# Two DMA queues instead of one, means in the edge weights, early index copies, and z added on TensorE, in a graph network kernel

## The chip, the cores and the metric

The kernel runs on one core of one Trainium2 chip. The metric is the device time of one execution in microseconds (us); lower is better. An engine of the core has its own queue of instructions and works it off in order: TensorE (PE in the profile, PEld for its weight loads), VectorE (DVE), ScalarE (ACT), GpSimd (POOL) and the sync engine (SP). Transfers are started by an instruction in one of these queues and run on 16 DMA engines. The queues meet through semaphores.

## The reference, cut to what matters

Node features x (50000 x 128), 25000 edges sorted by their destination, one weight u per edge. Two spline convolutions, a residual layer norm, an edge and node MLP, a second residual layer norm:

```python
def spline_conv(x, src, dst, u, W, root, bias):
    h = jnp.einsum('nd,kdo->kno', x, W)
    msg = (1.0 - u)[:, None] * h[0][src] + u[:, None] * h[1][src]
    agg = jax.ops.segment_sum(msg, dst, num_segments=n)
    cnt = jax.ops.segment_sum(jnp.ones_like(u), dst, num_segments=n)
    agg = agg / jnp.maximum(cnt, 1.0)[:, None]
    return agg + x @ root + bias

def _L1_gnn_ref(x, edge_index, edge_attr, u, batch, W1a, b1a, W1b, b1b, W2a, b2a, W2b, b2b):
    h = jnp.concatenate([x[row], edge_attr], axis=1)
    h = jax.nn.relu(h @ W1a + b1a) @ W1b + b1b
    agg = segment_sum(h, col) / jnp.maximum(cnt, 1.0)[:, None]
    h2 = jnp.concatenate([x, agg, u[batch]], axis=1)
    return jax.nn.relu(h2 @ W2a + b2a) @ W2b + b2b

x = _layernorm(x + _L0(x))     # two spline_conv, one behind the other
x = _layernorm(x + _L1(x))
```

## The kernel before

Nodes are worked in 98 groups of 512 (four tiles of 128), edges in 98 groups of 256 (two of 128). A setup sorts out which rows of the message table hold the edges of which node tile (`start_row`), and lays the sources, weights and inverse counts of the edges into SBUF (`src_all`, `u_all`, `omu_all` = 1 - u, `ends_all`). Then three passes follow, each a block of its own, with a barrier between them:

- Pass one (`first_phase`): per edge group the rows of x are gathered, transposed, multiplied by both W1 matrices and mixed by u into messages, which are stored in DRAM. Per node group x is loaded, four windows of the message table are loaded, and x1 = x @ root1 + means + b1 is made on TensorE; the means are a product of the windows with a one-hot of the destinations that carries the inverse counts. x1 is stored, and z = x + x1 @ root2 is stored.
- Pass two (`second_phase`): the same for the edges with W2 and rows of x1. Per node group z and the windows are loaded, the means and b2 are summed in PSUM (bank 6 or 7), VectorE adds z into `val` (L1007), takes moments (L675, L682), ACT norms out of `val` (L711), and y is stored.
- Pass three (`third_phase`): the MLPs, the second norm, the output.

In all three `run_steps` writes, for each engine, a step that handles edge group g and node group n = g - LAG (8 or 9); the steps of 24 groups are laid out, the rest run in a loop of eight steps. A step's order on an engine is the order of the code; `g.back(2)` is the group two before. GpSimd's step is `gather`: a copy of the 256 source numbers into `src_now` (L578), a wait for that copy, two indirect DMAs (L582). SP's step in pass one is: message store (L592), load of x (L633), four window loads (L617), stores of x1 and z (L642); in pass two the message store, the load of z, four windows and the store of y. Every fourth group SP also loads sixteen window starts into registers ahead of its windows. A window load waits for the messages that it reads and for its buffer; a node load waits for its buffer of eight; stores wait for their data. ACT's step in pass one is the first part of the messages (L556), the copy of x1 (L900), two copies of transposes (L905, L548) and the bias (L912); in pass two L556, the deviation (L691), L548 and the norm (L711). The one-hot (L649) is four operations on VectorE with two per-partition operands, `rel_all` and `inv_all`.

There is a second path (`sum_messages`) for edge lists that the windows can't serve; it isn't taken with these inputs.

Of the kernel before, what the change touches and what calls it, by code (L numbers as in the profile page):

```python
# [80 lines left out]
def build(nc, x, src, dst, edge_attr, edge_weight, W1, root1, b1, W2, root2, b2,  # L81
# [33 lines left out]
    with ctx:  # L115
# [73 lines left out]
        src_all = sb("src_all", [P, G, V], I32)  # L189
# [32 lines left out]
        src_now = sb("src_now", [P, 4, V], I32)  # L222
# [66 lines left out]
        with nc.Block() as block:  # L289
# [108 lines left out]
            def _(dve):  # L398
# [7 lines left out]
                dve.memset(start_row[:, :], 0)  # L406
                dve.wait_ge(s_ld, 16 * LISTS)
# [39 lines left out]
                dve.tensor_copy(src_all[:, :, :].rearrange("p g v -> p v g"), by_tile[:, 0, :, :])  # L447
# [31 lines left out]

                dve.wait_ge(s_whi, 1)  # L480
# [22 lines left out]
        class ConvEdges:  # L503
# [14 lines left out]
            def gather(self, pool, g, top):  # L518
                if g.real():
                    if g.follows(4):  # L520
                        pool.wait_ge(self.s_T, g.back(4).done(1))
                    gather_rows(pool, g, top, self.table, self.s_idx, self.s_got, self.s_go)

# [26 lines left out]
            def first_part(self, act, g):  # L550
                if g.real():
# [3 lines left out]
                    for v in range(V):  # L555
                        a = act.activation(part0[:, g.slot(2), v, :], bank[1 + g.slot(2)][:, v * 2 * D:v * 2 * D + D], ACT.Copy,  # L556
                                           scale=at_group(omu_all, g)[:, v:v + 1])
                    a.then_inc(self.s_t0, 1)

            def mixed(self, dve, g):  # L560
                if g.real():
# [5 lines left out]
                    for v in range(V):  # L567
                        d = dve.scalar_tensor_tensor(out=self.buffer[:, g.slot(4), v, 0:D],  # L568
                                                     in0=bank[1 + g.slot(2)][:, v * 2 * D + D:(v + 1) * 2 * D],
                                                     scalar=at_group(u_all, g)[:, v:v + 1], in1=part0[:, g.slot(2), v, :],  # L570
# [5 lines left out]

        def gather_rows(pool, g, top, table, s_idx, s_got, s_go):
            pool.tensor_copy(src_now[:, g.slot(4), :], at_group(src_all, g)).then_inc(s_idx, 1)  # L578
            pool.wait_ge(s_idx, g.done(1))
            pool.sem_inc(s_go, 1)  # L580
            for v in range(V):
                pool.indirect_dma_start(erows[:, g.slot(4), v, :], None, table,  # L582
                                        IndirectOffsetOnAxis(ap=src_now[:, g.slot(4), v:v + 1], axis=0),
# [60 lines left out]
        def make_onehot(dve, n, iota, s_oh, s_ag):  # L644

            if n.follows(2):
                dve.wait_ge(s_ag, n.back(2).done(1))
            for t in range(U):
# [8 lines left out]
        class Norm:  # L657


            def __init__(self, name):  # L660
                self.s_v = sem(name + "_value_ready")
# [42 lines left out]
            def apply(self, act, n, s_put):  # L704
                if n.real():
# [4 lines left out]
                    for t in range(U):  # L710
                        a = act.activation(done[:, k, t, :], val[:, k, t, :], ACT.Identity, bias=nmr[:, k, t:t + 1], scale=rstd[:, k, t:t + 1])  # L711
# [7 lines left out]
        def sum_messages(table):  # L719
# [7 lines left out]
            counts = window1[:, 2, 1, 0:U]  # L727

            def node_group(number, first):
                with nc.Block() as block:  # L730
# [24 lines left out]
                    def _(dve):  # L755
# [20 lines left out]
                        dve.reciprocal(window1[:, 1, :, INV], counts).then_inc(s_all, 1)  # L776
# [497 lines left out]
```

## Time and profile before

| | us |
|---|---|
| runs, median of 3 (lowest to highest) | 1929.51 (1925.2 to 1931.81) |
| profiled execution, its time | 1931.77 |
| its span, first to last instruction | 1929.9 |
| busy: TensorE / VectorE / ScalarE / GpSimd | 1621.6 / 1206.2 / 1046.0 / 808.2 |
| mean granted TensorE clock (1 is 2.4 GHz) | 0.947 |

Pass one runs from about 48 to 575 us of the span, pass two from 580 to 1045, pass three from 1050 to the end. Matmuls are pipelined and their ends are modelled, so a busy TensorE isn't TensorE at its peak. The granted clock is a mean over the stretch, between two levels, 2.4 GHz (1.00) and 1.2 GHz (0.50). The DMA share is the mean busy share of the 16 DMA engines. In a timeline an operation that is repeated back to back stands as one line with its count; a bracket at its end names the idle time of the engine before it and what ended it. Transfers that an engine starts stand under its queue (SPq).

### The profile page before, as it was taken

The numbers are of one execution on the slowest core, as the hardware profiler recorded it, in microseconds if no ns is written. First come the engines' busy times: TensorE is split into PE (matmuls) and PEld (weight loads), VectorE is DVE, ScalarE is ACT, GpSimd is POOL, SyncE is SP. The second block draws the span as 40 slices with busy tenths as digits, with TensorE's granted clock in tenths as the row PEclk, the third lists the DMA queues.
The fourth block names the chain that finished last, engine by engine and source line by source line (L and its number), as shares of the span: only waits on it lengthen the run. The fifth ranks groups of instructions, "written<-read, shape, count | busy, mean of one in ns | idle before, by whom it ended". The sixth has DMA issues, their size and how long they took to land. (4 is left out here: it accounts for less than half of the span.)

```text
span 1929.9 us, 45422 instructions
## 1 busy us (share of the span) xinstructions
PE 1621.6 (84%) x11022; PEld 1460.2 (76%) x11022; DVE 1206.2 (63%) x4467; ACT 1046.0 (54%) x2555; POOL 808.2 (42%) x1196
## 2 busy tenths in 40 slices
PE   2599899999966666666663999999999999999997
PEld 1399888888864555555453899999999999999986
DVE  4266555555643977887884466666666666666666
ACT  0255555555532755565653455656656565665655
POOL 0664444454306644554521644343433434344311
PEclk9999999999985988888885999999999999999999
DMA  1488888888864888888885644444444444444431
GB/s 45 117 254 266 253 262 259 263 267 257 265 221 136 250 227 233 233 235 233 234 229 150 172 118 145 134 140 136 135 141 129 143 135 138 134 135 140 132 117 61
DMA packets 422885, 350.79 MB, mean 182 GB/s; under 512 B 46740, under 2 KB 350550, under 8 KB 422774
## 3 DMA queue, kind: packets, MB, share of 16 engines
q1 hardware_dynamic: 400646, 309.49, 53.1%
q0 software_dynamic: 18816, 38.57, 8.1%
q10 hardware_dynamic: 3312, 1.51, 0.3%
q8 instruction: 37, 0.61, 0.1%
q14 instruction: 74, 0.61, 0.1%
HBM read 207.83 MB, written 141.56 MB: 181 GB/s over the span
## 5 line engine op out<-in xcount | busy, mean ns | idle before, releaser
L649 DVE TENSOR_SCALAR onehot<-node_iota_u,rel_all,inv_all 128x128 f32<-128x128 f32 x784 | 222.3, 348 | 163.2 <-POOL inv_all L845 159.1
L711 ACT ACTIVATE done<-val,nmr,rstd 128x128 f32<-128x128 f32 x784 | 321.8, 490 | 0.8 <-DMA y_tab<-done 0.6
L1089 POOL TENSOR_TENSOR node_in<-node_in,b2b_bc 128x512 f32<-128x512 f32 x98 | 126.4, 1290 | 405.4 <-PE bank L1114 405.4
L582 POOL DMA_INDIRECT erows<-in_x_dram,src_now x196 | 201.0, 1026 | 113.6 <-POOL src_now L578 78.6
L582 POOL DMA_INDIRECT erows<-y_tab,src_now x196 | 199.7, 1019 | 111.6 <-POOL src_now L578 79.9
L582 POOL DMA_INDIRECT erows<-x_tab,src_now x196 | 198.4, 1012 | 111.5 <-POOL src_now L578 78.7
L539 PE MATMUL bank<-w,rowsT 128*128 128x256 f32 x784 | 236.7, 431 | 0.0
L556 ACT ACTIVATE part<-bank,omu_all 128x128 f32<-128x128 f32 x392 | 122.7, 364 | 207.4 <-PE bank L539 207.1
L691 ACT ACTIVATE std<-mv,eps 128x4 f32<-128x4 f32 x196 | 58.1, 296 | 296.6 <-DVE mv L682 296.6
L568 DVE SCALAR_TENSOR_TENSOR mess<-bank,u_all,part 128x128 f32<-128x128 f32 x392 | 118.4, 343 | 110.9 <-ACT part L556 110.9
L675 DVE BATCH_NORM_STATS2 stats<-val 128x6 f32<-128x128 f32 x784 | 170.3, 280 | 3.4
L979 PE MATMUL bank<-b_rows,ones 128*128 128x512 bf16 x98 | 41.8, 427 | 151.3 <-DMA window<-messages 132.9
L539 PEld LDWEIGHTS bank<-w,rowsT 128*128 128x128 f32 x784 | 156.9, 222 | 15.7
L1227 DVE TENSOR_TENSOR aggT_lo<-bank,aggT_hi 128x512 fp32r<-128x512 f32 x98 | 67.8, 692 | 149.8 <-ACT aggT_hi L1191 149.8
L1211 DVE TENSOR_TENSOR edgeT_lo<-bank,edgeT_hi 128x512 fp32r<-128x512 f32 x98 | 67.8, 692 | 145.6 <-ACT edgeT_hi L1174 145.6
L1162 PE MATMUL bank<-w2b,node_hid 128*128 128x128 f32 x784 | 151.3, 275 | 1.0 <-DVE val L1223 1.0
L1163 PE MATMUL bank<-w2b,node_hid 128*128 128x128 f32 x784 | 151.6, 275 | 0.0
L578 POOL COPY src_now<-src_all 128x2 int32 (+1 forms) x294 | 56.4, 192 | 206.0 <-issue 123.6
L979 PEld LDWEIGHTS bank<-b_rows,ones 128*128 128x128 bf16 x98 | 9.6, 98 | 174.7 <-issue 78.5
L1162 PEld LDWEIGHTS bank<-w2b,node_hid 128*128 128x128 f32 x784 | 126.1, 191 | 8.9 <-ACT node_hid L1199 1.1
L981 PEld LDWEIGHTS bank<-window,onehot 128*128 128x128 f32 x784 | 126.0, 229 | 3.9
L530 PE MATMUL bank<-ident,erows 128*128 128x128 f32 x392 | 83.1, 297 | 53.1 <-DMA erows<-in_x_dram,src_now 29.9
(168 smaller groups left out, 4436.1 us busy)
## 6 DMA issues: line engine op xcount, KB each, us to landing
window<-messages SPq DMA_DIRECT2D x784, 64.0 KB
window<-messages SPq DMA_DIRECT2D x392, 65.0 KB
node_in<-in_x_dram SPq DMA_DIRECT2D x98, 256.0 KB
x_tab<-val SPq DMA_DIRECT2D x98, 256.0 KB, 2.9
z_tab<-done SPq DMA_DIRECT2D x98, 256.0 KB
node_in<-z_tab SPq DMA_DIRECT2D x98, 256.0 KB, 3.4
y_tab<-done SPq DMA_DIRECT2D x98, 256.0 KB
node_in<-y_tab SPq DMA_DIRECT2D x98, 256.0 KB
```

What stands on the lines that cost most here:

```text
L530: mm = pe.transpose(bank[0][:, v * P:(v + 1) * P], erows[:, g.slot(4), v, :], ident[:, :])
L539: mm = pe.matmul(bank[1 + g.slot(2)][:, v * 2 * D:(v + 1) * 2 * D], rowsT[:, g.slot(2), v * P:(v + 1) * P], self.w[:, :, :].rearrange("p k ...
L556: a = act.activation(part0[:, g.slot(2), v, :], bank[1 + g.slot(2)][:, v * 2 * D:v * 2 * D + D], ACT.Copy, scale=at_group(omu_all, g)[:, v ...
L568: d = dve.scalar_tensor_tensor(out=self.buffer[:, g.slot(4), v, 0:D], in0=bank[1 + g.slot(2)][:, v * 2 * D + D:(v + 1) * 2 * D], scalar=at ...
L582: pool.indirect_dma_start(erows[:, g.slot(4), v, :], None, table, IndirectOffsetOnAxis(ap=src_now[:, g.slot(4), v:v + 1], axis=0), bounds_ ...
L649: d = dve.tensor_scalar(onehot[:, n.slot(2), t, :], iota[:, :], rel_all[:, bass.ds(n.number * U + t, 1)], inv_all[:, bass.ds(n.number * U ...
L675: d = dve.bn_stats(stats[:, k, t, :], val[:, k, t, :])
L711: a = act.activation(done[:, k, t, :], val[:, k, t, :], ACT.Identity, bias=nmr[:, k, t:t + 1], scale=rstd[:, k, t:t + 1])
L981: mm = pe.matmul(tiles(sums)[:, t, :], onehot[:, n.slot(2), t, :], window[:, n.slot(4), t, :], start=False, stop=(t == U - 1))
L1089: pool.tensor_tensor(node_in[:, n.slot(8), :, :], node_in[:, n.slot(8), :, :], b2b_bc[:, :].unsqueeze(1).to_broadcast([P, U, D]), ALU.add) ...
L1162: pe.matmul(tiles(bank[7])[:, u, :], node_hid[:, n2.slot(2), 0, u * P:(u + 1) * P], w2b[:, 0, :], start=True, stop=False)
L1163: mm = pe.matmul(tiles(bank[7])[:, u, :], node_hid[:, n2.slot(2), 1, u * P:(u + 1) * P], w2b[:, 1, :], start=False, stop=True)
```

## The change

1. The stores of x1 and z (pass one), and the load of z and the store of y (pass two), move from SP's queue to ACT's, to the end of ACT's step. SP has no tail of steps for them any more.
2. In passes one and two the mean is no longer taken in the one-hot: two new arrays, `u_mean` and `omu_mean`, are u and 1 - u times the inverse count of the edge's destination, made in the setup, and the messages are mixed with these. The one-hot is then one plain comparison over 512 columns. Pass three keeps the weighted one (`make_weighted_onehot`).
3. The copy of the source numbers (`fetch_sources`) runs one group ahead of its gather, into eight slots instead of four, in all three passes.
4. In pass two TensorE adds z into the PSUM sum by a product with the identity. Sums stand in four banks (4 to 7) instead of two. The moments and the norm read them there; `val` and VectorE's sum go. TensorE's wait for a free bank is on the norm of the group four back, and it waits for the loaded z.
5. The path that isn't taken divides the sums instead of storing inverse counts.

```diff
+        src_all = sb("src_all", [P, G + 1, V], I32)
+        u_mean = sb("u_mean", [P, G, V])
+        omu_mean = sb("omu_mean", [P, G, V])
...
-        src_now = sb("src_now", [P, 4, V], I32)
+        src_now = sb("src_now", [P, 8, V], I32)
...
+                inv_by_tile = bank[6][:, 0:V * G].rearrange("p (v g) -> p v g", v=V)
+                for mean, plain in ((u_mean, u_all), (omu_mean, omu_all)):
+                    dve.tensor_tensor(mean[:, :, :].rearrange("p g v -> p v g"), plain[:, :, :].rearrange("p g v -> p v g"),
+                                      inv_by_tile, ALU.mult)
...
                     gather_rows(pool, g, top, self.table, self.s_idx, self.s_got, self.s_go)
+                fetch_sources(pool, g.back(-1), self.s_idx, self.s_T)
...
-            def first_part(self, act, g):
+            def first_part(self, act, g, weights):
...
-                                           scale=at_group(omu_all, g)[:, v:v + 1])
+                                           scale=at_group(weights, g)[:, v:v + 1])
...
-            def mixed(self, dve, g):
+            def mixed(self, dve, g, weights):
...
+        def fetch_sources(pool, g, s_idx, s_T):
+            if g.real():
+                if g.follows(8):
+                    pool.wait_ge(s_T, g.back(8).done(1))
+                pool.tensor_copy(src_now[:, g.slot(8), :], at_group(src_all, g)).then_inc(s_idx, 1)
+
         def gather_rows(pool, g, top, table, s_idx, s_got, s_go):
-            pool.tensor_copy(src_now[:, g.slot(4), :], at_group(src_all, g)).then_inc(s_idx, 1)
             pool.wait_ge(s_idx, g.done(1))
...
             if n.follows(2):
                 dve.wait_ge(s_ag, n.back(2).done(1))
+            dve.tensor_tensor(onehot[:, n.slot(2), :, :], iota[:, :].unsqueeze(1).to_broadcast([P, U, P]),
+                              rel_all[:, bass.ds(n.number * U, U)].unsqueeze(2).to_broadcast([P, U, P]), ALU.is_equal).then_inc(s_oh, 1)
+
+        def make_weighted_onehot(dve, n, iota, s_oh, s_ag):
...
-                        d = dve.bn_stats(stats[:, k, t, :], val[:, k, t, :])
+                        d = dve.bn_stats(stats[:, k, t, :], self.values[k][:, t, :])
...
-                        a = act.activation(done[:, k, t, :], val[:, k, t, :], ACT.Identity, bias=nmr[:, k, t:t + 1], scale=rstd[:, k, t:t + 1])
+                        a = act.activation(done[:, k, t, :], self.values[k][:, t, :], ACT.Identity, bias=nmr[:, k, t:t + 1], scale=rstd[:, k, t:t + 1])
...
# first_phase, SP
-                            store_nodes(sp, n.back(4), x1_tab, four_nodes, x1, s_x1, s_px1)
-                            store_nodes(sp, n.back(4), z_tab, four_nodes, z, s_z, s_pz)
-                        run_steps(sp, LAG, 4, step, edges, nodes)
+                        run_steps(sp, LAG, 0, step, edges, nodes)
...
# first_phase, ACT
+                            store_nodes(act, n.back(4), x1_tab, four_nodes, x1, s_x1, s_px1)
+                            store_nodes(act, n.back(4), z_tab, four_nodes, z, s_z, s_pz)
+                        run_steps(act, LAG, 4, step, edges, nodes)
...
# second_phase
-            norm = Norm("nodes2")
+            norm = Norm("nodes2", [tiles(bank[4 + k]) for k in range(4)], s_ag)
...
# second_phase, SP
-                            load_nodes(sp, n.back(-3), z_tab, tile_nodes, s_x, (norm.s_v,))
-                            store_nodes(sp, n.back(4), y_tab, tile_nodes, done, norm.s_y, s_put)
...
# second_phase, TensorE
-                                if n.follows(2):
-                                    pe.wait_ge(norm.s_v, n.back(2).done(1))
-                                sums = bank[6 + n.slot(2)]
+                                if n.follows(4):
+                                    pe.wait_ge(norm.s_y, n.back(4).done(1))
+                                sums = bank[4 + n.slot(4)]
                                 pe.matmul(sums[:, :], ones[:, :], b2_rows[:, :, :].rearrange("p u f -> p (u f)"), start=True, stop=False)
+                                pe.wait_ge(s_x[n.slot(8)], n.landed(16, 8))
+                                pe.matmul(sums[:, :], ident[:, :], node_in[:, n.slot(8), :, :].rearrange("p u f -> p (u f)"),
+                                          start=False, stop=False)
...
# second_phase, ACT
                             norm.apply(act, n.back(3), s_put)
+                            load_nodes(act, n.back(-3), z_tab, tile_nodes, s_x, (s_ag,))
+                            store_nodes(act, n.back(4), y_tab, tile_nodes, done, norm.s_y, s_put)
...
# second_phase, VectorE
                             if n1.real():
-                                dve.wait_ge(s_x[n1.slot(8)], n1.landed(16, 8))
-                                if n1.follows(4):
-                                    dve.wait_ge(norm.s_y, n1.back(4).done(1))
-                                dve.wait_ge(s_ag, n1.done(1))
-                                dve.tensor_tensor(val[:, n1.slot(4), :, :], tiles(bank[6 + n1.slot(2)]), node_in[:, n1.slot(8), :, :],
-                                                  ALU.add).then_inc(norm.s_v, 1)
-                            e.mixed(dve, g.back(2))
+                                norm.moments(dve, n1)
+                            e.mixed(dve, g.back(2), u_mean if joined else u_all)
                             norm.scales(dve, n.back(2))
-                            norm.moments(dve, n1)
```

## Rows read from the trace of the kernel before

**Rows 1.** Windows: stretch, its us, busy us by engine, clock, DMA share, GB/s.
```profile
110.00:170.00 60.00, 60.00 (x448) 56.09 (x447) 39.45 (x122) 35.77 (x81) 32.52 (x62) 1.00 0.88 267
200.00:500.00 300.00, 275.17 (x1963) 248.74 (x1964) 174.85 (x536) 158.94 (x356) 149.37 (x297) 1.00 0.86 261
630.00:670.00 40.00, 23.99 (x154) 20.02 (x155) 37.85 (x182) 28.16 (x88) 26.97 (x36) 1.00 0.90 256
700.00:980.00 280.00, 181.70 (x942) 148.52 (x941) 223.28 (x1056) 162.28 (x500) 138.86 (x187) 0.86 0.82 233
1120.00:1800.00 680.00, 680.00 (x5034) 637.99 (x5034) 431.64 (x1491) 417.02 (x948) 271.18 (x314) 1.00 0.46 137
```

The five busy times are those of PE, PEld, DVE, ACT and POOL, each with its count of instructions.

**Rows 2.** Waits of SP's queue, 200 to 500 us: total us, times, longest.
```profile
SPq L642 <- DVE done L923: 3.5, 13, 0.4
```

**Rows 3.** Timeline of SP's queue in pass one: start us, us, issue.
```profile
304.51 0.39 SPq L633 DMA_DIRECT2D node_in<-in_x_dram  x1
...
307.39 0.35 SPq L642 DMA_DIRECT2D x_tab<-val  x1
307.84 0.38 SPq L642 DMA_DIRECT2D z_tab<-done  x1
308.48 0.33 SPq L592 DMA_DIRECT2D messages<-mess  x1
...
344.55 0.36 SPq L633 DMA_DIRECT2D node_in<-in_x_dram  x1
```

**Rows 4.** The same in pass two.
```profile
791.29 0.41 SPq L642 DMA_DIRECT2D y_tab<-done  x1
791.97 0.35 SPq L592 DMA_DIRECT2D messages<-mess  x1
792.51 0.41 SPq L633 DMA_DIRECT2D node_in<-z_tab  x1
793.25 1.93 SPq L617 DMA_DIRECT2D window<-messages  x4
...
827.21 0.41 SPq L642 DMA_DIRECT2D y_tab<-done  x1
```

**Rows 5.** Timeline of TensorE in pass one, one step.
```profile
130.73 0.60 PE L859 MATMUL bank<-ident,node_in 128*128 128x128 f32 x4
...
132.98 1.03 PE L539 MATMUL bank<-w,rowsT 128*128 128x256 f32 x4
...
135.17 0.60 PE L859 MATMUL bank<-ident,node_in 128*128 128x128 f32 x4
```

**Rows 6.** Groups by line: shapes, count, busy us, mean ns, idle before.
```profile
L711 ACT ACTIVATE done<-val,nmr,rstd 128x128 f32<-128x128 f32 x784 | 321.8, 490 | 0.8 <-DMA y_tab<-done 0.6
L556 ACT ACTIVATE part<-bank,omu_all 128x128 f32<-128x128 f32 x392 | 122.7, 364 | 207.4 <-PE bank L539 207.1
L649 DVE TENSOR_SCALAR onehot<-node_iota,rel_all,inv_all 128x128 f32<-128x128 f32 x392 | 107.0, 345 | 2.8 <-issue 2.3 <-PE bank L981 0.3
L1007 DVE TENSOR_TENSOR val<-bank,node_in 128x512 f32<-128x512 f32 x98 | 67.1, 685 | 15.6 <-PE bank L981 15.4
L418 DVE TENSOR_TENSOR same<-dst_f 98x511 f32<-98x511 f32 x1 | 0.7, 684 | 0.0
```

**Rows 7.** Timeline of GpSimd, one turn in pass one's edge-only steps.
```profile
57.34 0.19 POOL L578 COPY src_now<-src_all 128x2 int32<-128x2 int32 x1
58.34 1.02 POOL L582 DMA_INDIRECT erows<-in_x_dram,src_now  x1 [0.81 <-POOL src_now L578]
59.66 1.00 POOL L582 DMA_INDIRECT erows<-in_x_dram,src_now  x1 [0.30 <-issue]
```

**Rows 8.** Windows of 10 us with the highest DMA share of their pass.
```profile
300.00:310.00 10.00, 8.65 (x63) 7.82 (x62) 5.89 (x18) 5.08 (x12) 4.78 (x10) 1.00 0.94 280
660.00:670.00 10.00, 5.18 (x34) 4.33 (x35) 9.31 (x43) 6.89 (x23) 6.67 (x9) 1.00 0.95 275
```

**Rows 9.** Timeline of SP's queue in early pass two: a long issue.
```profile
645.63 1.41 SPq L642 DMA_DIRECT2D y_tab<-done  x1
```

More of the change, by code:

```diff
@@ L522, in gather, with first_gathers @@
                     gather_rows(pool, g, top, self.table, self.s_idx, self.s_got, self.s_go)
+                fetch_sources(pool, g.back(-1), self.s_idx, self.s_T)
+            def first_gathers(self, pool, top):
+                fetch_sources(pool, Group(0, 0, G, EDGES, E), self.s_idx, self.s_T)
+                for n in range(2):
+                    self.gather(pool, Group(0, n, G, EDGES, E), top)
             def transposes(self, pe, g):
@@ L647, in make_onehot @@
                 dve.wait_ge(s_ag, n.back(2).done(1))
+            dve.tensor_tensor(onehot[:, n.slot(2), :, :], iota[:, :].unsqueeze(1).to_broadcast([P, U, P]),
+                              rel_all[:, bass.ds(n.number * U, U)].unsqueeze(2).to_broadcast([P, U, P]), ALU.is_equal).then_inc(s_oh, 1)
+        def make_weighted_onehot(dve, n, iota, s_oh, s_ag):
+            if n.follows(2):
+                dve.wait_ge(s_ag, n.back(2).done(1))
             for t in range(U):
@@ L727, in sum_messages @@
             counts = window1[:, 2, 1, 0:U]
+            shares = window1[:, 2, 2, 0:U]
             def node_group(number, first):
@@ L775, in _ @@
                         dve.wait_ge(s_sum, EDGE_TILES + 2)
-                        dve.reciprocal(window1[:, 1, :, INV], counts).then_inc(s_all, 1)
+                        dve.reciprocal(shares, counts).then_inc(s_sum, 1)
+                        dve.wait_ge(s_sum, EDGE_TILES + 3)
+                        for u in range(U):
+                            dve.tensor_scalar(window1[:, 1, u, 0:D], window1[:, 1, u, 0:D], shares[:, u:u + 1], None, ALU.mult)
+                        dve.memset(window1[:, 1, :, INV], 1.0).then_inc(s_all, 1)
                 for s in summing:
@@ L846, in _ @@
                         if edges:
[L847 to L848 removed]
+                            e.first_gathers(pool, top)
                         run_steps(pool, LAG, 0, step, edges, nodes)
@@ L993, in step @@
                             norm.apply(act, n.back(3), s_put)
-                        run_steps(act, LAG, 3, step, edges, nodes)
+                            load_nodes(act, n.back(-3), z_tab, tile_nodes, s_x, (s_ag,))
+                            store_nodes(act, n.back(4), y_tab, tile_nodes, done, norm.s_y, s_put)
+                        run_steps(act, LAG, 4, step, edges, nodes)
+                        if nodes:
+                            all_stored(act, s_put, 4)
                     @block.vector
@@ L1043, in third_phase @@
             s_o = sem("nodes3_output_products")
-            norm = Norm("nodes3")
+            norm = Norm("nodes3", [val[:, k, :, :] for k in range(4)], sem("nodes3_value_ready"))
             LAG = 9
@@ L1082, in gather @@
                                 gather_rows(pool, g, top, y_tab, s_idx, s_got, s_go)
+                            fetch_sources(pool, g.back(-1), s_idx, s_eT)
                         def step(g, n):
```

37 lines of the change are left out of this document (16 added, 21 removed).

## The prediction

> **What bounds the kernel now.** I read three views: the windows by stage, the waits, and the sync engine's (SP's) queue in order of time. The windows show three regimes [rows 1]. In pass three (1120 to 1800 us) TensorE is busy in all of the 680 us, and the diff leaves its work there alone. In pass one TensorE is busy for 60.00 of 60 us from 110 to 170, but for 275 of 300 from 200 to 500. In pass two no compute engine is full (700 to 980: VectorE 223 of 280, TensorE 182, ScalarE 162), and the 16 DMA engines stand at 0.82, as they stand at 0.86 in pass one. An engine that is full early and no longer so later lives on a lead that something slower uses up.
>
> That something is SP's queue. In 300 us of pass one it waits for 3.5 us in all [rows 2], and in 700 to 980 the same view has no row for it: it issues without a pause. In pass one [rows 3] eight turns, from one node load to the eighth after it, take 344.55 - 304.51 = 40.04 us, 5.00 us a step. In pass two [rows 4] eight turns between y stores take 827.21 - 791.29 = 35.92 us, 4.49 us a step. An issue takes 0.35 to 0.41 us, four windows 1.93 us, and some 0.2 us of register work stand between two issues. So both passes go at the pace at which one queue can issue. Two pitches, 5.00 and 4.49, are what the change can move.
>
> **The change part by part.** *Two stores leave SP in pass one.* x1 (0.35) and z (0.38), the 0.10 between them and one gap of 0.2 are 1.03 us, so SP's step falls from 5.00 to 3.97 [rows 3]. *The y store and the z load leave it in pass two:* 0.41 and 0.41 with gaps of 0.27 and 0.19 [rows 4], 1.28; I count 1.2, and SP's step falls to 3.3.
>
> They go to ScalarE's (ACT's) queue. ACT is busy 158.9 / 60 = 2.65 us a step in pass one (300 us at 5.00 are 60 steps) and 162.3 / 62.4 = 2.60 in pass two [rows 1]. No row shows ACT issuing beside its compute work. Lower end: nothing, where the issue runs while ACT's datapath still works; upper end: all of it, two issues of 0.41 with 0.2 each, 1.2 us, which makes 3.85 and 3.8. Both ends are under what follows, so I take the upper one. What is queued behind ACT's new waits is the next group's first part of the messages (L556), and for it the mix on VectorE and the message store. The waits ask for z of the group four back, the product of the group five back, and ACT's own result of a step ago, all at least a step old. The stores' cover is ACT's idle time; without it they would cost up to 1.2 us of ACT a step.
>
> *TensorE adds z in pass two.* A 512-column fp32 identity product is not in the trace. The nearest row is L539: two products of 256 columns, in all the same columns, start at 132.98 and take 1.03 us at full clock, with the end modelled [rows 5]. I take 0.9; at half clock it would be 1.8. VectorE's 223.3 us from 700 to 980 are 3.58 a step (280 / 4.49 = 62.4 steps), so its 37.9 us from 630 to 670 are 10.6 steps; TensorE has 24.0 us there, 2.3 us a step, at a granted clock of 1.00 [rows 1]; with z 3.2 us. Of its new waits, that on the loaded z stands in front of the window products and of L539, but z is loaded three groups ahead. The one on the norm four groups back replaces one on VectorE's sum two groups back, and that norm ends about where the next step's sums start: no stall at a step above 3.3.
>
> *VectorE* loses the sum L1007 (685 ns) and makes the one-hot in one comparison of 512 instead of four of 128 (345 ns each) [rows 6]. A comparison of that width, out of SBUF, takes 684 ns (L418). At worst the broadcast operands eat the gain. Its 3.58 us a step in pass two come to about 2.5. The moments now read PSUM: L1007 with a PSUM operand takes as long as L418 without, so I take 0; bounds are 0.1 us either way. The norm on ACT (L711, 490 ns from SBUF) may gain: the nearest row from PSUM, with one pointer operand less, has 364 ns (L556). I take 0, the other end is a gain of 4 x 0.126 = 0.5 us a step. VectorE and ACT do not set the step after the change, so neither end moves the sum.
>
> *Index copies a step early.* GpSimd's turn is copy 0.19, a gap of 0.81 up to the first gather, 1.02, a gap of 0.30, 1.00: 3.32 us [rows 7]. With the copy a step old I let the first gap become like the second: 0.5 us less. Its new wait, for the transposes seven groups back, is met, since the gather ahead of it asked for later ones. In the full steps GpSimd is hidden (149 of 300 us [rows 1]); its turn counts only while edges run alone, some eight steps at the head of each pass, 24 steps x 0.5 = 12 us. If TensorE is late there instead, nothing.
>
> *Means in the weights* put two products of 196 columns and a small fill into the setup, ahead of everything; against L418 (511 columns, 684 ns [rows 6]) that is 0.8 us more, at most 1.4.
>
> **What is late next.** Pass one: TensorE's own step with nothing to wait for is 135.17 - 130.73 = 4.44 us [rows 5]; SP has 3.97, ACT 3.85, and the DMA engines work 5.00 x 0.86 = 4.30 us a step. They were never seen full: the highest shares of a 10 us stretch are 0.94 in pass one and 0.95 in pass two [rows 8]. At 0.94 the step is 4.30 / 0.94 = 4.57 us, above TensorE's 4.44. Pass two: the DMA engines work 4.49 x 0.82 = 3.68 us, at 0.95 that is 3.88 us; ACT 3.8, SP 3.3, TensorE 3.2, VectorE 2.5. So I forecast 4.57 and 3.88, with the DMA engines as the new bound of both.
>
> Sum, in the profiled run (1931.8 us, span 1929.9). Of a pass's 98 groups I leave out four in pass one while it fills, and fourteen in pass two for the fill and the last eight, where TensorE runs at low clock and pays z in full. Pass one 94 x 0.43 = 40; pass two 84 x 0.61 = 51; heads 12; setup -1: 102 us. 1931.8 - 102 = 1829.8. The median of the runs, 1929.5, is 2.3 under the profiled run, so 1827 us.
>
> **The rivals.** *Transfers are no limit.* The share is a mean of what packets took, and two queues may move more at the same share. Then TensorE sets pass one (4.44) and SP pass two (3.3, if ACT hides its issues): 94 x 0.56 + 84 x 1.19 + 11 = 164, 1765 us. For it: TensorE was full for 60 us at a share of 0.88 [rows 1]. Against: such a step in pass two would need a share above 1.
>
> *Transfers are the limit already.* In the stretches where the passes lived on their lead the DMA engines moved 267 GB/s against 261, and 256 against 233 [rows 1], and there an issue on SP once took 1.41 instead of 0.42 us [rows 9], as if the queue below were full. If those rates are all there is, the steps become 5.00 x 261 / 267 = 4.89 and 4.49 x 233 / 256 = 4.09: 94 x 0.11 + 84 x 0.40 + 11 = 55, 1874 us. The Trainium skill ("DMA: Bandwidth & Descriptors", section "Issuing engines are not separate DMA queues") speaks for this one: transfers started from several engines run on the same 16 DMA engines, and sharing the start saves only the sequencer's issue time, "which is usually small relative to the DMA itself". By that rule this case holds; the trace agrees on the shared engines, but its rows have the issue time as the whole step, so the rule's "small" is not met here.
>
> *Slower.* ACT's issues cannot be hidden and stretch under load, and as ACT is in order, the next part of the messages and the norm wait behind each. It decides from (5.00 - 2.65) / 2 - 0.2 = 0.98 us an issue in pass one and 0.75 in pass two. At the 1.41 us seen once [rows 9], ACT's step would be 2.65 + 2 x 1.61 = 5.87 and 5.82: 94 x 0.87 + 84 x 1.33 - 11 = 183 us more, 2112 us. Against: 1.41 is a single row, most are at 0.41.
>
> *It does not do what it says.* SP, freed, stands waiting for the landing of the messages that its window loads ask for, and the pitches stay; only the heads gain: 1918 us, or nothing.
>
> **How the numbers follow.** Forecast 0.57, transfers no limit 0.14, transfers the limit already 0.20, slower 0.06, no effect 0.03. The predicted time is the forecast's, 1827. The range has to leave out no more than 2 in 10, so it reaches from the first rival, 1762, past the second, to 1880. A measurement of this kernel tells about 0.3% from no change; by the cases faster is 0.91, same 0.03, slower 0.06.
>
> **What would show it.** SP's queue gets waits in passes one and two, and its steps are shorter than 5.00 and 4.49. The DMA share in the full steps is near 0.94. TensorE is full or nearly so in pass one. In pass two its granted clock is nearer to 1.00 than now (0.86 with some 2.3 us of full-clock work in 4.49; 1.00 from 630 to 670 with the same work in 40 / 10.6 = 3.8 [rows 1]); were it to stay near 0.5, the step would be TensorE's 6.4 us. ACT shows no idle time behind its own issues. GpSimd's gap ahead of the first gather is 0.3. Pass three keeps its length. The prediction is wrong if ACT's issues take over 0.75 us each, if the DMA share stays where it is while SP waits, or if the comparison of 512 takes longer than the four it replaces.

## The result, and the profile after

The changed kernel takes 1801.0 us (median; 1796.65 to 1806.08), the kernel before 1929.4 beside it: a ratio of 0.9338, with a 95% interval of 0.9306 to 0.9369. The gain is 128 us where 102 were forecast. The profiled execution's span falls from 1929.9 to 1794.8 us.

The first thing to read is where the passes begin. Each opens with GpSimd's first copy of source numbers, so three rows of GpSimd's timeline (start us, us, operation, idle time before it) cut the span into setup and passes. Before:

```profile
47.99 0.18 POOL L578 COPY src_now<-src_all 128x2 int32<-128x2 int32 x1 [44.63 <-issue]
578.88 0.18 POOL L578 COPY src_now<-src_all 128x2 int32<-128x2 int32 x1 [16.12 <-issue]
1050.77 0.18 POOL L578 COPY src_now<-src_all 128x2 int32<-128x2 int32 x1 [60.90 <-issue]
```

After:

```profile
49.73 0.18 POOL L595 COPY src_now<-src_all 128x2 int32<-128x2 int32 x1 [46.37 <-issue]
527.15 0.18 POOL L595 COPY src_now<-src_all 128x2 int32<-128x2 int32 x1 [16.50 <-issue]
914.17 0.18 POOL L595 COPY src_now<-src_all 128x2 int32<-128x2 int32 x1 [50.26 <-issue]
```

Pass one takes 477.4 us where it took 530.9 (-53.5), pass two 387.0 where it took 471.9 (-84.9), and pass three 880.6 where it took 879.1. The setup ends 1.7 us later; over the kernels below its end lies between 45.9 and 50.5 us also where its work is the same, so nothing is to be read from that.

The windows of after (stretch, its us, busy us of PE, PEld, DVE, ACT and POOL, clock, DMA share, GB/s) answer to [rows 1]:

```profile
110.00:170.00 60.00, 60.00 (x449) 56.18 (x448) 33.42 (x80) 35.38 (x80) 37.84 (x67) 1.00 0.95 290
200.00:500.00 300.00, 300.00 (x2240) 281.17 (x2239) 167.61 (x402) 179.15 (x402) 167.78 (x321) 1.00 0.95 296
620.00:820.00 200.00, 181.58 (x966) 136.03 (x966) 155.51 (x738) 141.09 (x456) 133.11 (x174) 0.98 1.01 298
1000.00:1700.00 700.00, 700.00 (x5171) 655.68 (x5170) 443.74 (x1535) 427.42 (x972) 281.83 (x320) 1.00 0.45 136
```

In pass one TensorE is now busy in 300 of 300 us, where it had 275. Its steps are the 4.43 us that it had early in pass one before [rows 5], here from one node group's transposes to the next on its timeline:

```profile
303.71 0.60 PE L884 MATMUL bank<-ident,node_in 128*128 128x128 f32 x4
308.14 0.60 PE L884 MATMUL bank<-ident,node_in 128*128 128x128 f32 x4
```

In pass two no compute engine but TensorE comes near its limit (181.58 of 200 us, at a clock of 0.98 instead of 0.86), the transfers run at a share of 1.01 (a share can pass 1 a little), and GpSimd has three instructions a step (a copy and two gathers): 174 / 3 = 58 steps in 200 us, 3.45 us a step. For before the same count is 132 in 200 us (700 to 900), 4.55. Counts of matmuls give some 2% more, since some of their records are missing; steps are therefore taken from GpSimd's counts.

### The profile page after: what moved, and what is told of

It is laid out like the page before. It is cut to its first block and busy times, and to the rows that moved or that the text cites. A ratio compares the mean times of both kernels' runs of the same rounds, so it can differ in the third digit from the quotient of the medians.

```text
span 1794.8 us, 44691 instructions
## 1 busy us (share of the span) xinstructions
PE 1637.6 (91%) x11218; PEld 1457.7 (81%) x11218; DVE 1077.1 (60%) x3784; ACT 1032.4 (58%) x2555; POOL 834.7 (47%) x1199
## 5 line engine op out<-in xcount | busy, mean ns | idle before, releaser
L570 ACT ACTIVATE part<-bank,omu_mean 128x128 f32<-128x128 f32 x392 | 122.6, 363 | 163.3 <-PE bank L553 158.3
L553 PE MATMUL bank<-w,rowsT 128*128 128x256 f32 x784 | 215.2, 400 | 0.0
L953 DVE TENSOR_TENSOR done<-bank,node_in 128x512 f32<-128x512 f32 x98 | 67.8, 692 | 187.1 <-PE bank L912 181.2
L582 DVE SCALAR_TENSOR_TENSOR mess<-bank,u_mean,part 128x128 f32<-128x128 f32 x392 | 118.9, 345 | 93.2 <-ACT part L570 91.1
L737 ACT ACTIVATE done<-val,nmr,rstd 128x128 f32<-128x128 f32 x392 | 161.0, 491 | 0.0
L737 ACT ACTIVATE done<-bank,nmr,rstd 128x128 f32<-128x128 f32 x392 | 148.0, 474 | 0.1
L1009 PEld LDWEIGHTS bank<-window,onehot 128*128 128x128 f32 x784 | 105.5, 196 | 48.2 <-issue 48.2
L1227 ACT ACTIVATE node_hid<-bank,c_col 128x512 f32<-128x512 f32 x196 | 123.0, 679 | 5.1 <-PE bank L263 5.1
L937 ACT ACTIVATE x1T<-bank,b_col 128x512 f32<-128x512 f32 x98 | 67.3, 687 | 94.1 <-PE bank L897 94.1
L544 PEld LDWEIGHTS bank<-ident,erows 128*128 128x128 f32 x392 | 51.7, 147 | 85.3 <-issue 40.9
```

The lines of the kernel that those rows point to most:

```text
L544: mm = pe.transpose(bank[0][:, v * P:(v + 1) * P], erows[:, g.slot(4), v, :], ident[:, :])
L553: mm = pe.matmul(bank[1 + g.slot(2)][:, v * 2 * D:(v + 1) * 2 * D], rowsT[:, g.slot(2), v * P:(v + 1) * P], self.w[:, :, :].rearrange("p k ...
L737: a = act.activation(done[:, k, t, :], self.values[k][:, t, :], ACT.Identity, bias=nmr[:, k, t:t + 1], scale=rstd[:, k, t:t + 1])
L953: dve.tensor_tensor(z[:, n3.slot(4), :, :], tiles(bank[7]), node_in[:, n3.slot(8), :, :], ALU.add).then_inc(s_z, 1)
L1009: mm = pe.matmul(tiles(sums)[:, t, :], onehot[:, n.slot(2), t, :], window[:, n.slot(4), t, :], start=False, stop=(t == U - 1))
L1227: act.activation(node_hid[:, n1.slot(2), m, :], bank[5 + m][:, :], ACT.Relu, bias=c2_col[:, m:m + 1]).then_inc(s_hr, 1)
```

## What the experiments were, in one table

Lengths of the passes are those between the first copies, as above; steps of pass two are 200 us over half the gathers of 620 to 820 us (700 to 900 for the two slowest kernels). Ratios are to the kernel before on the same chip. The passes and steps come from one profiled execution each, and that of the changed kernel, at 1796.65 us, is the fastest of its four: differences of a few us between passes say little.

| kernel | median us | ratio, 95% interval | pass one | pass two | pass three | step, pass two |
|---|---|---|---|---|---|---|
| before | 1929.4 | 1 | 530.9 | 471.9 | 879.1 | 4.55 |
| after | 1801.0 | 0.9338 (0.9306 to 0.9369) | 477.4 | 387.0 | 880.6 | 3.45 |
| issues_only | 1817.6 | 0.9429 (0.9405 to 0.9453) | 479.1 | 411.5 | 879.6 | 3.74 |
| issues_back | 1931.4 | 1.0022 (1.0009 to 1.0035) | 529.8 | 468.8 | 880.5 | 4.44 |
| z_on_vector | 1809.6 | 0.9392 (0.9368 to 0.9416) | 478.3 | 395.5 | 880.6 | 3.60 |
| weighted | 1802.0 | 0.9332 (0.9297 to 0.9367) | 478.7 | 392.3 | 882.5 | 3.51 |
| copies_late | 1795.8 | 0.9326 (0.9289 to 0.9364) | 479.3 | 388.4 | 880.6 | 3.51 |
| index4 | 1779.4 | 0.9240 (0.9211 to 0.9269) | 470.2 | 381.2 | 877.0 | 3.48 |
| z_once | 1789.8 | 0.9285 (0.9262 to 0.9307) | 478.9 | 379.5 | 880.6 | 3.51 |
| index4_z_once | 1757.8 | 0.9114 (0.9089 to 0.9139) | 470.1 | 362.7 | 877.3 | 3.28 |
| index4_store | 1784.5 | 0.9242 (0.9210 to 0.9273) | 469.5 | 389.6 | 877.1 | 3.64 |
| index4_z_once_store | 1739.8 | 0.9017 (0.8992 to 0.9043) | 470.9 | 347.1 | 876.9 | 3.10 |

The first five split the change into its parts; the last five ask what holds pass two at 3.45 us.

## Which part brought the gain

**issues_only**, the kernel before with the four issues on ACT:

```diff
# first_phase: SP's step loses, ACT's step gains at its end
+                            store_nodes(act, n.back(4), x1_tab, four_nodes, x1, s_x1, s_px1)
+                            store_nodes(act, n.back(4), z_tab, four_nodes, z, s_z, s_pz)
# second_phase
+                            load_nodes(act, n.back(-3), z_tab, tile_nodes, s_x, (norm.s_v,))
+                            store_nodes(act, n.back(4), y_tab, tile_nodes, done, norm.s_y, s_put)
```

> The kernel before with one part of the change: the stores of x1 and z (pass one) and the load of z and the store of y (pass two) at the end of ACT's step. Theory (SP's queue alone was the bound of both passes, and the rest of the change only keeps other engines out of the way): pass one falls from 530.9 us to the changed kernel's 477.4, TensorE full at 4.43 us a step. In pass two VectorE still has 3.58 us a step, so gathers stand some 3.65 us apart instead of 4.21 before and 3.45 after, pass two about 410 us instead of 471.9 and 387.0: in all some 1930 - 53 - 60 = 1817 us. Rival (the z product, the one-hot and the index copies carry a large part of the gain): the pitch of pass two stays near 4.2 us, and the time near 1875 us. Second rival (ACT's two issues cannot be hidden): ACT shows idle time behind them and pass two is over 4 us a step.

It took 1817.6 us: 112 of the 128 us are this part. Pass one is at the changed kernel's length (479.1), and the windows of this kernel show why the rest of the change can add nothing there, and why it can in pass two:

```profile
200.00:500.00 300.00, 300.00 (x2234) 280.70 (x2234) 197.69 (x612) 178.66 (x399) 156.50 (x317) 1.00 0.96 295
620.00:820.00 200.00, 129.38 (x795) 107.01 (x795) 188.13 (x901) 138.07 (x424) 118.92 (x160) 0.97 0.94 278
```

TensorE is full in pass one. In pass two VectorE is busy in 188.13 of 200 us: with the issues gone from SP it is the next limit, at 3.74 us a step. SP now waits for it, as the waits of SP's queue from 620 to 820 us show:

```profile
SPq L592 <- DVE mess L568: 19.2, 28, 1.6
SPq L614 <- DMA messages<-mess: 4.2, 10, 1.0
```

**issues_back**, the changed kernel with those four issues on SP again, all else as changed.

```diff
-                            store_nodes(act, n.back(4), x1_tab, four_nodes, x1, s_x1, s_px1)
+                            store_nodes(sp, n.back(4), x1_tab, four_nodes, x1, s_x1, s_px1)
...
-                            load_nodes(act, n.back(-3), z_tab, tile_nodes, s_x, (s_ag,))
+                            load_nodes(sp, n.back(-3), z_tab, tile_nodes, s_x, (s_ag,))
```

> The changed kernel with the four issues back on SP's queue, all else as changed. Theory (SP's queue is the bound as soon as it has eight issues a step): steps of 5.00 and 4.49 us again, TensorE's share in pass one back to 275 of 300, time 1801 + 53 + 85 = 1939, less a few us, so 1920 to 1940. Rival (z on TensorE, the plain one-hot and early copies bring a gain of their own): 1850 to 1900 us.

It took 1931.4 us. With one queue all other parts together are worth nothing, and both passes have their old lengths within some 3 us (the ratio, 1.0022, is even a little above 1). So SP's queue was the limit of both. With SP relieved, TensorE is next in pass one, at 4.43 us a step; in pass two, without the other parts, VectorE, at 3.74.

**z_on_vector**, the changed kernel with z added on VectorE into `val`:

```diff
-                                pe.matmul(sums[:, :], ident[:, :], node_in[:, n.slot(8), :, :].rearrange("p u f -> p (u f)"),
-                                          start=False, stop=False)
...
+                                dve.tensor_tensor(val[:, n1.slot(4), :, :], tiles(bank[6 + n1.slot(2)]), node_in[:, n1.slot(8), :, :],
+                                                  ALU.add).then_inc(norm.s_v, 1)
```

> The changed kernel with z added on VectorE into val again (two banks for the sums, moments and norm out of SBUF), all else as changed. VectorE has 2.71 us a step in pass two of the changed kernel and gets 0.69 more, 3.40; TensorE falls from some 3.15 to 2.3 us. Theory G and theory D alike (GpSimd's turn or the transfers at 3.45 us set the pass): the time moves by less than 10 us. Rival (the z product is what makes room): VectorE with its waits comes to 3.6 us or more, or the granted clock falls to the 0.86 of before: 15 to 40 us slower, 1816 to 1841 us.

1809.6 us, 8.6 more than the changed kernel; the intervals touch, but pass two is 8.5 us longer in the profiles too. The time is within what the first theory allowed, at its edge, but the step, 3.60 us, is the one that the rival named. VectorE's share is 0.86 there (171.31 of 200 us), so no compute engine is busy throughout; TensorE waits for windows and for VectorE's one-hot. The sum of two banks, taken by VectorE, makes a chain that the four banks don't have; which link of it costs the 0.15 us was not separated.

**weighted**, the changed kernel with the inverse counts in the one-hot again in passes one and two, and u and 1 - u as the weights of the messages (cut to pass two's one-hot):

```diff
-                                make_onehot(dve, n, node_iota, s_oh, s_ag)
+                                make_weighted_onehot(dve, n, node_iota, s_oh, s_ag)
```

> The changed kernel with the inverse counts in the one-hot again in passes one and two: four comparisons of 345 ns instead of one of 694, and u, 1 - u as weights of the messages. VectorE's step in pass two goes from 2.75 to 3.44 us, just under the 3.50 us step; in pass one from 2.48 to 3.2, far under 4.43. Theory D: the time moves by less than 5 us, 1801 to 1806. Rival (VectorE's order counts, as where z on VectorE made the step 3.59): pass two at 3.6 us a step, 8 to 15 us slower, up to 1816.

1802.0 us: no difference to 1801.0 that can be told, though pass two is 5.3 us longer in the profiled execution (here the slowest of its four). VectorE has 174.44 of 200 us and still room. Taken out of the changed kernel alone, the plain one-hot costs nothing, and the z product 8.6 us; with both out (and the early copies, worth nothing, as the next kernel shows) VectorE is full and it is 16.6, as issues_only shows. Two parts that each relieve the same engine don't add up.

**copies_late**, the changed kernel with each copy in its own gather's turn again, behind the wait for a free buffer:

```diff
                     gather_rows(pool, g, top, self.table, self.s_idx, self.s_got, self.s_go)
-                fetch_sources(pool, g.back(-1), self.s_idx, self.s_T)
...
         def gather_rows(pool, g, top, table, s_idx, s_got, s_go):
+            pool.tensor_copy(src_now[:, g.slot(8), :], at_group(src_all, g)).then_inc(s_idx, 1)
             pool.wait_ge(s_idx, g.done(1))
```

> The changed kernel with each copy of the source numbers directly ahead of its own gather again, in all three passes. Theory (the gap of 0.81 us belongs to any copy that stands ahead of a gather, not to the wait for that copy): heads and pass two keep their 3.32 us turn, time 1801 within 3 us. Rival, the prediction's step (the early copy shortens the heads by 12 us): 1813 us.

1795.8 us (0.9326, against 0.9338): the early copies are worth nothing. GpSimd's timeline of the changed kernel, one turn of the edge-only steps, answers to [rows 7]:

```profile
58.19 0.19 POOL L595 COPY src_now<-src_all 128x2 int32<-128x2 int32 x1
59.19 1.02 POOL L601 DMA_INDIRECT erows<-in_x_dram,src_now  x1 [0.81 <-POOL src_now L595]
60.52 1.00 POOL L601 DMA_INDIRECT erows<-in_x_dram,src_now  x1 [0.30 <-issue]
61.52 0.19 POOL L595 COPY src_now<-src_all 128x2 int32<-128x2 int32 x1
```

The gap of 0.81 us stays, and the turn is 3.33 us, as before. The code says why nothing could move here. `fetch_sources(g + 1)` is the last thing in turn g, and `gather_rows(g + 1)` the first in turn g + 1; in the edge-only steps and in all of pass two GpSimd has nothing between them. So the copy directly ahead of a gather is still that gather's own, and the gather still waits for it. What has changed is only that the copy now stands ahead of the wait for a free buffer instead of behind it. The text that introduces the change, and the expectations of **index4** and **copies_late**, take the copy for one group early; in these steps it isn't.

Where other GpSimd work does stand between the two, the gap changes. In pass three the addition of b2b lies there. Two rows of **after**, and behind them three of **copies_late**:

```profile
1300.22 1.29 POOL L1116 TENSOR_TENSOR node_in<-node_in,b2b_bc 128x512 f32<-128x512 f32 x1 [4.69 <-PE bank L1142]
1301.68 1.04 POOL L601 DMA_INDIRECT erows<-y_tab,src_now  x1 [0.16 <-issue]
1300.56 1.29 POOL L1114 TENSOR_TENSOR node_in<-node_in,b2b_bc 128x512 f32<-128x512 f32 x1 [4.09 <-PE bank L1139]
1301.80 0.18 POOL L596 COPY src_now<-src_all 128x2 int32 x1
1302.79 1.04 POOL L600 DMA_INDIRECT erows<-y_tab,src_now  x1 [0.81 <-POOL src_now L596]
```

In pass one's full steps two operations of the window lie between, the second a copy that the gather doesn't need, and the gap behind it has a median of 0.59 us (0.16 to 0.93, 200 to 500 us) where copies_late has 0.81. GpSimd waits for others in both passes (ahead of the addition above, 4.69 us), so the shorter gap is worth no time there. Whether the 0.81 us is the wait for the copy's data, or a time of the gather that longer work ahead of it covers, no run separates.

## What holds pass two at 3.45 us

There are two candidates: GpSimd's turn (3.33 us with nothing stretched), and the transfers (share 1.01). GpSimd's groups of after, 620 to 820 us (count, busy us, mean ns of one, idle before and what ended it):

```profile
L601 POOL DMA_INDIRECT erows<-x_tab,src_now x116 | 120.5, 1039 | 66.6 <-POOL src_now L595 46.2 <-issue 16.7 <-PE bank L544 3.7
L595 POOL COPY src_now<-src_all 128x2 int32 x58 | 12.7, 220 | 0.3
```

Busy and idle make up the 200 us, and only 3.7 us of the idle time was ended by another engine. GpSimd is full, although its busy share is 0.67.

**index4** takes three of four copies away:

```diff
-                pool.tensor_copy(src_now[:, g.slot(8), :], at_group(src_all, g)).then_inc(s_idx, 1)
+                pool.tensor_copy(src_now[:, g.slot(8):g.slot(8) + 4, :], src_all[:, bass.ds(g.number, 4), :]).then_inc(s_idx, 1)
```

> The changed kernel with the source numbers of four groups copied at once, every fourth group, instead of one copy a group. In the changed kernel the gap of 0.81 us between a copy and the gather behind it stayed although the copy was a group early; so GpSimd's turn stayed at 3.32 us and gathers of pass two stand 3.45 us apart. With one copy in four the mean turn is 2.62 + 1.00 / 4 = 2.87 us. Theory G (GpSimd's turn sets pass two): its gathers come to TensorE's work of some 3.2 us a step, 98 x 0.25 = 24 us, and the heads of the passes gain up to 3 x 8 x 0.45 = 11 us: about 1766 us. Theory D (the DMA engines, share 1.00 in pass two, set it): the pitch stays at 3.45 us, only the heads gain: 1790 to 1800 us.

1779.4 us, faster than both kernels, and by neither theory. The three passes gain 7.2, 5.8 and 3.6 us, which is more than the heads were said to give; but the full steps of pass two keep their length. Its window from 620 to 820 us:

```profile
620.00:820.00 200.00, 182.86 (x978) 135.90 (x978) 157.72 (x749) 142.03 (x460) 121.93 (x129) 0.99 1.00 302
```

And the group of its gathers in that stretch:

```profile
L601 POOL DMA_INDIRECT erows<-x_tab,src_now x115 | 119.2, 1036 | 77.9 <-PE bank L544 42.3 <-issue 26.7 <-POOL src_now L595 8.9
```

GpSimd now waits 42.3 us for TensorE to give buffers back, and the step is still 3.48. So something else stands at the same height.

**z_once** takes a quarter of pass two's transfers away and leaves the compute. An issue of ACT's queue goes with them, and TensorE then waits for a buffer's first load alone:

```diff
-                            load_nodes(act, n.back(-3), z_tab, tile_nodes, s_x, (s_ag,))
+                            if n.static and n.back(-3).number < 8:
+                                load_nodes(act, n.back(-3), z_tab, tile_nodes, s_x, (s_ag,))
```

> The changed kernel, but in pass two z is loaded for the first eight node groups only (the later groups add those rows again, so y is not the reference's); every instruction of the compute engines stays. A step of pass two then moves a quarter less (256 KB of some 1.05 MB). Theory D (the DMA engines, share 1.00 at 298 GB/s, set the 3.50 us step of the changed kernel): the share falls and the step comes down to what is next, GpSimd's turn of 3.32 us: 84 x 0.18 = 15 us less, 1786. Rival (TensorE's and the other engines' own chain of 3.50 us sets it): the step stays and the share falls to 0.75, within 4 us of 1801.

The time, 1789.8 us, looks like theory D, but the step does not: 114 gathers in 200 us, 3.51 us, at a DMA share of 0.79. The group of its gathers, 620 to 820 us:

```profile
L601 POOL DMA_INDIRECT erows<-x_tab,src_now x114 | 120.9, 1060 | 65.0 <-POOL src_now L595 46.2 <-issue 15.1 <-PE bank L544 3.7
```

GpSimd is as full as in after, and TensorE waits for its gathered rows. The gain is in the tail, where the last node groups run without gathers: on GpSimd's timeline its idle time ahead of pass three's first copy is 38.15 us instead of 50.26.

```profile
907.90 0.18 POOL L595 COPY src_now<-src_all 128x2 int32<-128x2 int32 x1 [38.15 <-issue]
```

**index4_z_once** takes both away.

> Both: four groups' source numbers in one copy, and z loaded for the first eight node groups only (y is not the reference's). With one copy in four alone the time was 1779.4 us and a step of pass two 3.48. Theory D: with GpSimd's turn at 2.87 and a quarter of the transfers gone, the step falls to TensorE's own work, 182.86 of 200 us at 3.48 = 3.19 us: 84 x 0.29 = 24 us less, 1755. Rival (neither is the limit): the step stays near 3.48 and the time within 4 us of 1779.

1757.8 us. Now the step falls, to 3.28, but not to TensorE's work. Its window from 620 to 820 us shows TensorE at 185 of 200 us and the transfers at 0.84:

```profile
620.00:820.00 200.00, 185.09 (x1009) 141.91 (x1024) 163.82 (x781) 149.45 (x483) 127.77 (x137) 1.00 0.84 237
```

The waits of SP's queue have no row in this stretch, and its timeline has 44 steps from one set of window loads to another in 794.21 - 648.50 = 145.71 us, 3.31 us a step:

```profile
648.50 1.92 SPq L636 DMA_DIRECT2D window<-messages  x4
...
794.21 1.91 SPq L636 DMA_DIRECT2D window<-messages  x4
```

That is SP's queue at its own pace again, and the 3.3 us that the prediction gave it. In after SP waits little more, 7 us in these 200, 0.12 us a step, and its four window loads take 2.04 us in the mean of 55 sets (1.90 to 2.91) instead of 1.95 of 60 (1.90 to 2.17): 0.09 us a step more. Together that is 0.21 us, where 3.31 and 3.45 are 0.14 apart, so SP's queue can't be told from the other limits by its waits. Whether SP or the transfers hold index4 at 3.48, the last pair asks.

**index4_store** and **index4_z_once_store** move pass two's message store to ACT as well, so that SP has the windows alone:

```diff
# second_phase, SP
-                            e.store(sp, g.back(3))
# second_phase, ACT
                             norm.apply(act, n.back(3), s_put)
+                            e.store(act, g.back(3))
```

> Four groups' source numbers in one copy (1779.4 us alone), and in pass two the store of the messages also on ACT's queue, so that SP has the four windows only. In that kernel without this second edit, pass two stood at 3.48 us a step with the DMA share at 1.00 and SP almost without waits, and SP's step with issues that nothing stretches is 3.31 us, of which the message store and its gaps are some 0.55. Theory D (the DMA engines set 3.48): the step stays, the time is within 5 us of 1779. Theory S (SP's queue is again what sets the pace): the step falls towards TensorE's 3.19, 84 x 0.29 = 24 us less, 1755. ACT, 0.71 busy, gets 0.55 us a step: if it cannot hide that, slower than 1779.

> The same with z loaded for the first eight node groups only (y is not the reference's). Without the move of the message store SP issued in pass two without a wait, 3.31 us a step, at a DMA share of 0.84 (1757.8 us). Theory (there SP's queue sets the pace): SP's step falls to some 2.8, TensorE's own work of 185.09 / 200 x 3.31 = 3.06 us is next: 84 x 0.2 = 17 us less, 1741. Rival (something else sets 3.31): within 4 us of 1758.

With all transfers the move brings nothing: 1784.5 us, 0.9242 against 0.9240; in the profiled execution pass two is 8 us longer, at a step of 3.64 us and a share of 0.97. This is not a clean test: the message store now stands behind ACT's work, and SP waits 52 of 200 us for messages to land, where it waited 4 in index4.

```profile
SPq L633 <- DMA messages<-mess: 41.0, 29, 3.7
SPq L635 <- DMA messages<-mess: 10.8, 11, 2.5
```

With z's loads gone the move brings 18 us, 1739.8, although SP waits there too (23 of 200 us), and TensorE is full for the first time in pass two:

```profile
620.00:820.00 200.00, 197.37 (x1078) 152.34 (x1093) 174.07 (x839) 159.41 (x516) 135.91 (x145) 1.00 0.88 253
```

So four limits lie within 0.4 us in pass two: GpSimd's turn (3.33 unstretched, 3.45 to 3.51 as it runs), the transfers (3.48), SP's issues (3.31) and TensorE (3.10). In the changed kernel GpSimd and the transfers are level: taking away either alone leaves the full steps at 3.48 to 3.51, taking away both shows SP, and freeing SP as well shows TensorE. That the transfers hold index4 at 3.48 is read from the step to index4_z_once, 3.28 at a share of 0.84. The ACT issue and the wait for z that go with the loads are not separated from them, but in index4 none of ACT's idle time from 620 to 820 us ends with an issue, and TensorE doesn't wait ahead of the z product. Why single gathers and the gaps between them stretch (in z_once 1060 ns a gather, and gaps of up to 1.7 us that end in nothing the profile shows) stays open.

The Trainium skill ("DMA: Bandwidth & Descriptors", section "Issuing engines are not separate DMA queues") says that transfers from several engines share the 16 DMA engines and that a second issuer only saves issue time. The runs agree as far as they go: one more issue moved off SP is worth 18 us at a share of 0.84 (from index4_z_once to index4_z_once_store), and nothing at 1.00, where SP got the new wait as well (index4_store). The same sentence calls the saved issue time usually small; in this kernel it is 112 us (issues_only).

## The prediction, step by step

**SP's queue sets both passes.** Right, by issues_only and issues_back. The waits of SP's queue in after have no row from 200 to 500 us and two from 620 to 820:

```profile
SPq L633 <- DMA messages<-mess: 4.1, 8, 0.9
SPq L635 <- DMA messages<-mess: 2.9, 6, 0.8
```

So the sign that the prediction named, waits on SP's queue, is nearly absent: 0.12 us a step in pass two and nothing in pass one, where TensorE is full and SP's queue yet shows no wait. There SP's queue is filled by longer work: some sets of four window loads take up to 3.07 us (200 to 500 us), and the gap ahead of the windows in every fourth step, where the window starts are loaded into registers, is mostly 2.4 to 3.3 us from 200 to 400 us, where it was 1.7 to 2.4 before. What stretches these the runs don't say. A queue without waits in this view is thus no proof that it sets the pace: the reading of [rows 2] came out right, but the two runs above are its proof.

**The DMA engines as the new limit of both passes, at a share of 0.94 and 0.95.** This is the term that was mis-sized, and in pass one the limit that was misnamed: there TensorE is the new limit. The highest 10 us stretch before [rows 8] was taken for a ceiling; it was the most that was reached while one queue set the pace. In pass one the share is 0.95 over 300 us and TensorE is still full, so the step is 4.43 and not 4.57: 94 x 0.57 = 54 us, 53.5 measured, 40 forecast. In pass two it is 1.01 over 200 us, and the step 3.45 and not 3.88: 84 x (4.49 - 3.45) = 87, 84.9 measured, 51 forecast. That is 47 us too little in both; the missing 12 us of the next step, and pass three and the setup, bring it down to the 33 us by which the profiled gain (135) passed the forecast. Nor was the work of the DMA engines a fixed amount: 4.43 x 0.95 = 4.21 and 3.45 x 1.01 = 3.48 us a step, where 4.30 and 3.68 were carried over. The rival with no limit from transfers had pass one right (4.44) and pass two too low (3.3). That the time came out only 26 us under the forecast owes something to luck: 47 us too little in the passes stood against 12 too much in the heads.

**Index copies.** Wrong: the gap was to fall to 0.30 and stayed at 0.81, so the 12 us of the heads are missing. The premise failed, "the copy a step old": in the heads and in pass two the copy still stands directly ahead of its own gather. Where other work lies between, the gap did shrink (to 0.13 to 0.17 us in pass three from 1120 to 1700 us), but there it was hidden, as the prediction has it for the full steps. The same step took GpSimd off the list of what is late next, where its turn of 3.33 us belonged beside the transfers.

**ACT's issues.** The upper end was taken, 1.2 us a step; the lower held. In ACT's timeline of after, pass two, its datapath works while the issues (ACTq) run:

```profile
749.90 0.38 ACT L562 ACTIVATE rowsT<-bank 128x256 f32<-128x256 f32 x1
749.92 0.39 ACTq L652 DMA_DIRECT2D node_in<-z_tab  x1
750.16 0.47 ACT L737 ACTIVATE done<-bank,nmr,rstd 128x128 f32<-128x128 f32 x1
750.48 0.42 ACTq L661 DMA_DIRECT2D y_tab<-done  x1
750.51 1.17 ACT L737 ACTIVATE done<-bank,nmr,rstd 128x128 f32<-128x128 f32 x3
```

ACT's idle time ends with TensorE's products (58.4 us ahead of L570 in 620 to 820 us), none of it with an issue. The longest issue in 200 to 360 and 620 to 820 us took 0.65 us, under the 0.75 and 0.98 from which the slower rival decided.

**The operations.** The z product: 865.21 - 864.35 = 0.86 us from its start to the next product's (0.9 forecast). TensorE has 181.58 / 58 = 3.13 us a step (3.2) and VectorE 155.51 / 58 = 2.68 (2.5). On TensorE's timeline:

```profile
864.35 1.02 PE L1006 MATMUL bank<-node_in,ident 128*128 128x512 f32 x2
865.21 1.05 PE L1009 MATMUL bank<-window,onehot 128*128 128x128 f32 x8
```

And by groups, with shapes kept apart:

```profile
L667 DVE TENSOR_TENSOR onehot<-node_iota,rel_all 128x512 f32<-128x512 f32 x98 | 68.0, 694 | 3.8 <-issue 2.9 <-PE bank L1009 0.9
L701 DVE BATCH_NORM_STATS2 stats<-bank 128x6 f32<-128x128 f32 x392 | 87.0, 285 | 34.1 <-PE bank L1009 31.6 <-issue 2.0
L737 ACT ACTIVATE done<-bank,nmr,rstd 128x128 f32<-128x128 f32 x392 | 148.0, 474 | 0.1
```

The one-hot takes 694 ns (684 forecast); moments out of PSUM take 285 ns where those of pass three, out of SBUF, take 281; the norm takes 474 where it took 490 [rows 6], near the forecast of no gain and far from the other end, 364.

**Clock and pass three.** The clock of pass two rose to 0.98, as said, and pass three kept its length.

**The other rivals.** "The limit already" (267 and 256 GB/s) fell at 296 and 298 GB/s; "slower" and "no effect" fell with issues_only.

## What to carry to other kernels

When a queue's issues fill the step, moving some of them to an engine that has idle time can be the whole gain; the rest of a change then only matters where another engine is next in height, and that list must hold every engine's turn with its fixed gaps, GpSimd's above all. The highest share of a resource that was seen while something else set the pace is no ceiling for it. When one limit is removed and nothing moves, remove a second with it before calling the first harmless.

## What was not expected of the hardware

- The DMA share stood at 1.01 at 298 GB/s over 200 us (1.04 at 300 from 600 to 650) with issues from two queues and GpSimd's, where 0.95 had been the highest share of any 10 us before.
- A gather that stands directly behind its own copy on GpSimd starts 0.81 us after it; behind another gather the gap is 0.30, and behind the addition of 1.29 us 0.13 to 0.17. With one copy for four groups the other edge-only turns take 2.60 us, and the kernel takes 1779.4 us, 0.9240 (0.9211 to 0.9269) of before.
- Two issues a step on ACT's queue cost nothing that ACT's rows show.
